# Local attention on eight cores: values skip a layer's step 0, and key norms and out-projections move ahead of the weighted sums

**Profiler page.** One profiled execution on the slowest core, in us unless ns is written; L12 is line 12 of the kernel. 1 busy time (PEld: TensorE's weight loads), 2 busy tenths in 40 slices (PEclk: granted clock), 3 DMA queues, 4 the chain that ended last, 5 costly groups with the idle time before them and its releaser, 6 DMA issues. The chain is left out here.

```text
span 976.8 us, 18332 instructions; the slowest of 8 cores (950.6 to 976.8 us)
## 1 busy us (share of the span) xinstructions
PE 804.1 (82%) x6391; PEld 439.9 (45%) x6391; DVE 619.9 (63%) x1630; ACT 536.8 (55%) x1514; POOL 207.3 (21%) x255
## 2 busy tenths in 40 slices
PE   2567799672999999996898889898889989879987
PEld 1366333320232333333455545554564556456566
DVE  4996578654777777713675576466746655664663
ACT  2311368500555555573786576566846656765782
POOL 0100100000120000000563055205503530640340
PEclk9788589755899999997999988997999798998896
DMA  4100040045100000000620161024206203410210
GB/s 116 35 1 1 10 155 0 12 66 62 25 1 1 2 2 1 2 1 10 170 68 21 41 158 42 17 77 114 53 2 162 54 17 85 108 30 17 56 29 6
DMA packets 31365, 44.63 MB, mean 46 GB/s; under 512 B 6995, under 2 KB 27062, under 8 KB 30374
## 3 DMA queue, kind: packets, MB, share of 16 engines
q1 hardware_dynamic: 29100, 42.72, 18.3%
q10 hardware_dynamic: 1470, 0.57, 0.3%
q0 software_dynamic: 704, 0.18, 0.1%
HBM read 20.48 MB, written 0.13 MB: 21 GB/s over the span
## 5 line engine op out<-in xcount | busy, mean ns | idle before, releaser
L927 DVE TENSOR_REDUCE part_max<-psum 128x1 f32<-128x512 f32 (+3 forms) x256 | 148.5, 635 | 56.4 <-PE psum L794 54.0
L915 ACT ACTIVATE weights<-psum 128x936 f32<-128x936 f32 (+3 forms) x128 | 109.6, 886 | 100.1 <-PE psum L823 76.5
L1298 ACT ACTIVATE probs<-psum,neg_max,q_scale 128x86 f32<-128x86 f32 (+5 forms) x320 | 130.8, 425 | 44.9 <-DVE neg_max L1380 44.8
L1351 DVE TENSOR_TENSOR products<-psum,tabs 128x464 f32<-128x464 f32 (+5 forms) x192 | 89.5, 526 | 50.1 <-ACT sq_k L1268 34.1
L1436 POOL TENSOR_TENSOR probs<-probs,inv_sums 128x344 f32<-128x344 f32 (+5 forms) x96 | 63.8, 665 | 113.1 <-DVE inv_sums L1389 77.2
L1139 PE MATMUL psum<-ys,w_qk 128*128 128x464 f32 (+5 forms) x192 | 77.7, 530 | 8.9 <-PEq L1467 6.5
L1216 PE MATMUL psum<-turned_sb,v_win 86*64 86x54 f32 (+5 forms) x1280 | 56.5, 231 | 31.2 <-DVE turned_sb L1397 30.5
L794 PE MATMUL psum<-k_all,q_all 49*128 49x512 bf16 (+3 forms) x256 | 62.4, 406 | 23.8 <-DVE part_max L927 20.4
L1151 PE MATMUL psum<-w_v,ys 128*86 128x512 f32 (+5 forms) x160 | 81.4, 634 | 0.0
L1397 DVE COPY turned_sb<-psum 86x512 f32<-86x512 f32 (+5 forms) x96 | 56.8, 591 | 30.4 <-PE psum L1201 30.2
L1216 PEld LDWEIGHTS psum<-turned_sb,v_win 86*64 86x64 f32 (+5 forms) x1280 | 50.2, 143 | 42.5 <-DVE turned_sb L1397 41.1
(11 more groups left out here) (240 smaller groups left out, 1528.3 us busy)
## 6 DMA issues: line engine op xcount, KB each, us to landing
w_qk<-in_w_qk SPq DMA_DIRECT2D x6, 1024.0 KB
swapped<-products SPq DMA_DIRECT2D x32, 116.0 KB, 2.3
swapped<-products SPq DMA_DIRECT2D x32, 108.0 KB, 2.3
swapped<-products SPq DMA_DIRECT2D x32, 98.0 KB, 2.2
w_v<-in_w_v SPq DMA_DIRECT2D x6, 512.0 KB
wo<-in_w_out SPq DMA_DIRECT2D x6, 512.0 KB
swapped<-products SPq DMA_DIRECT2D x32, 90.5 KB, 2.2
swapped<-products SPq DMA_DIRECT2D x32, 81.5 KB, 2.2
```

Of the source, the lines that this page charges most:

```text
L915: act.activation(r.weights[:, g % 4, :, q0:BT], r.pairs[g % 2][:, :, q0:BT], ACT.Exp).then_inc(sem.exp_done, 1)
L927: dve.tensor_reduce(r.part_max[:, half, qt, kb:kb + 1], slot_bank(slot)[:, 0:max_keys(qt, kb)], AX.X, ALU.max).then_inc(sem.slot_taken, 1)
L1298: e = act.activation(r.probs[:, n % 3, part, g * kc:(g + 1) * kc], s_ps[part][:, g * kc:(g + 1) * kc], ACT.Exp, bias=r.neg_max[:, n % 2, i ...
L1351: dve.tensor_tensor(r.products[:, n % 2, j, x0:WIN], bank[:, 0:WIN - x0], r.tabs[:, s, j, x0:WIN], ALU.mult).then_inc(sem.multiplied, 1)
```

**Old kernel.**

| | before |
|---|---|
| median of 3 runs | 971.61 us (968.89 to 974.79) |
| profiled execution, its own time | 979.23 us |
| span of its slowest core (core 1) | 976.8 us |
| spans of the 8 cores | 950.6 to 976.8 us |
| mean granted TensorE clock of core 1 | 0.890 |
| PE busy | 804.1 us (82%) |
| DVE busy | 619.9 us (63%) |
| ACT busy | 536.8 us (55%) |
| POOL busy | 207.3 us (21%) |

**Task.**

```python
def attn_layer(x, Wqkv, qs, ksc, Wo):            # 16 heads of 64, x: tokens x 128
    q, k, v = split(x @ Wqkv)
    q, k = l2norm(q) * qs, l2norm(k) * ksc
    q = q * cos * scale + rotate_half(q) * sin * scale
    k = k * cos * inv + rotate_half(k) * sin * inv
    out = local_attention(q, k, v)               # windows of 32, each also sees the one before
    return out @ Wo
...
for i in range(6):
    x = attn_layer(shift_tokens(x), Wqkv[i], q_scale[i], k_scale[i], Wo[i]) + x
    x = ffn_layer(shift_tokens(x), ...) + x
```

**Modification.** In each layer the value projections are set in steps -4 to -1 and 1 to 4 (8 chunks), or -4 to -1, 1 and 2 (6 chunks); step 0 has none. In every step the key norms of unit t+4 and the out-projections run between `score` and `attend`, and no longer after the second turn; the query norms stay at the end of the step. The last of the eight out-projections moves to a step of its own, 9, behind the last weighted sums. ScalarE and VectorE copy the values in the steps in which TensorE makes them, as before.

```diff
--- before.py
+++ after.py
@@ -1080,12 +1080,14 @@
     mask = slice(sum(LAYERS[i].cols for i in range(l)), sum(LAYERS[i].cols for i in range(l + 1)))
     STEPS = range(-4, UNITS + 1)
 
+    VALUE_STEPS = (-4, -3, -2, -1, *range(1, lay.chunks - 3))
+
     def values_in(t):
 
-        return range(min(VS, 2 * (t + 4)), min(VS, 2 * (t + 4) + 2))
+        return range(2 * VALUE_STEPS.index(t), 2 * VALUE_STEPS.index(t) + 2) if t in VALUE_STEPS else ()
 
     def values_by(t):
-        return (v_done + min(VS, 2 * (t + 5))) // 2
+        return (v_done + 2 * sum(i <= t for i in VALUE_STEPS)) // 2
 
     def there(u):
         return 0 <= u < UNITS
@@ -1102,7 +1104,7 @@
         return l * (UNITS + 1) + t
 
     OUT_ORDER = (*range(1, UNITS), 0)
-    OUT_IN = {4: (1, 2), 5: (3, 4), 6: (5,), 7: (6,), 8: (7, 0)}
+    OUT_IN = {4: (1, 2), 5: (3, 4), 6: (5,), 7: (6,), 8: (7,), 9: (0,)}
 
     def v_bank(j):
         return (t_ps, o_ps)[j % 2]
@@ -1139,14 +1141,13 @@
                     pe.matmul(bank[:, 0:WIN - x0], r.w_qk[s][:, i, u * P:(u + 1) * P], r.ys[:, x0:WIN], start=True, stop=True
                               ).then_inc(sem.projected, 1)
 
-            def project_values(j):
+            def project_values(j, t):
                 half, c = j // lay.chunks, j % lay.chunks
 
                 if j >= 2:
                     pe.wait_ge(sem.v_copied[j % 2], (v_done + j) // 2)
-                u = j // 2 - 4
-                if u > 0:
-                    pe.wait_ge(*((sem.turned_copied, 2 * unit(u)), (sem.out_copied, slot(u)))[j % 2])
+                if t > 0:
+                    pe.wait_ge(*((sem.turned_copied, 2 * unit(t)), (sem.out_copied, slot(t)))[j % 2])
                 first = k0 + c * qc
                 pe.matmul(v_bank(j)[0:kc, :], r.ys[:, first:first + kc], r.w_v[s][:, half * BT:(half + 1) * BT], start=True, stop=True
                           ).then_inc(sem.v_made, 1)
@@ -1234,20 +1235,21 @@
                 if there(t + 4):
                     project(t + 4, range(2))
                 for j in values_in(t):
-                    project_values(j)
+                    project_values(j, t)
                 if there(t):
                     turn(t, 0)
                 if there(t + 2):
                     score(t + 2)
+                if there(t + 4):
+                    norms_k(t + 4)
+                project_out(t)
                 if t >= 0:
                     attend(t)
                 if there(t):
                     turn(t, 1)
                 if there(t + 4):
-                    norms_k(t + 4)
-                project_out(t)
-                if there(t + 4):
                     norms_q(t + 4)
+            project_out(UNITS + 1)
 
         @block.scalar
         def _(act):
```

**Effect.** Run time went up by 1.1%.

| | before | after |
|---|---|---|
| median | 970.25 us (964.32 to 974.79, 4 runs) | 983.33 us (976.00 to 985.85, 4 runs) |
| ratio after to before | | 1.0108 (95% interval 1.0059 to 1.0157) |
| profiled execution, its own time | 979.23 us | 984.71 us |
| PE busy on its slowest core | 804.1 us | 825.9 us |
| PE busy on core 4 | 779.0 us | 815.5 us |

The instructions are the same ones, but TensorE is busy for longer on every core, by 5.0 to 39.2 us: most of that is their pace. In the profiled execution after, cores 0 and 1 ran at a granted clock of 0.81 for 141.6 us; the rows here are therefore those of core 4, and the sums per core leave out every core that shows 0.81. In some executions one die runs for longer, at a lower clock, than the other (the kernel before once took 1016.01 us, with four cores at 0.79), and the ratios leave those out.

A forecast was written before the change was run, and what follows sets the result against it. TensorE was taken to set the pace in steps 0 to 3, standing still mostly ahead of the weighted sums and transposes. From 971.6 us, order -13, values +2 and clock -2 gave about 959 us, range 946 to 971.

The forecast's parts named there:

- the new order gains 13 us: Key norms and out-projections run inside TensorE's wait ahead of the weighted sums: some 2.2 us a layer, 13 us in six.
- Steps 6 and 7 were to gain 1.6 us a layer: In late steps the out-projection fills the wait ahead of the weighted sums: 1.6 us in steps 6 and 7 together.
- Steps 0 to 3 were to gain 0.3 us each: Key norms ahead of the weighted sums run inside the wait there: 0.3 us gained in each of steps 0 to 3.
- The loss at a layer's end: At the layer's end one out-projection no longer covers ScalarE's last copy: 0.6 us lost a layer.
- moving the values loses 2 us: Step 0 gains 1.5 us without the values, a later step takes 1.88 us back: 0.4 us lost a layer, 2 in all.
- half clock: a gain of 2 us: Behind step 0's idle time, most low-clock stretches stay with little less idle time there; 2 us of gain counted.
- The way to the other side that was named: Low clock in spared layers, twice 5 us; values delay step 4 or 2 by 1.9 us; about 979 us; chance 0.10.

**Why the prediction was wrong.**

The forecast was 959 us, 1.3% faster; the kernel took 983.33 us, 1.1% slower, a ratio of 1.0108 (1.0059 to 1.0157).

**Main cause.** Without the value projections TensorE stands for longer in step 0 of a layer (3.18 us instead of 2.34 in the old order, 2.31 instead of 1.51 in the new one), and more often works at half clock (1.2 of 2.4 GHz) afterwards; the new order, which was to pay for that, gained nothing. With the values moved alone the kernel was 2.1% slower (1.0126 to 1.0298), and its six layers 11.5 us longer per core: 86.0 us of their 518.3 ran at half clock, against 59.7 of 506.8 before. If half clock costs half its time, those 26.3 us cost 13.2, and without them the layers would have been 1.7 us shorter; at 0.41 us per us, as the cores of one kernel differ among themselves, they cost 10.8. With two matmuls that nobody reads put into step 0 the same kernel was only 0.5% slower than before (1.0010 to 1.0089). In the full change the same filler took half clock in steps 0 to 3 from 21.6 to 2.6 us a core and the six layers from 516.3 to 507.4 us, over the cores that never ran at a third clock, 0.81; a ratio could not be had for that kernel. Against the kernel before, the full change adds 9.5 us to the six layers; 9.4 of them came when the values were moved on top of the new order.

**Step "the new order gains 13 us": wrong.** The order alone gave a ratio of 0.9997 (0.9953 to 1.0040), and at full clock its layers were by that estimate 3.8 us longer. Of the 13 us, 7 were to come from steps 0 to 3 and 6 from the steps behind them. Steps 0 to 3 did get 12.3 us shorter (192.3 to 180.0, over six layers), though with 15.2 us less at half clock in them; but from step 4 to the last out-projection the layers got 6.2 us longer (118.2 to 124.4), and their feed-forward parts 4.3 us (76.1 to 80.4).
- Steps 6 and 7 were to gain 1.6 us a layer. All turns share one PSUM bank, so there are two waits in a step: the sums wait for VectorE to copy the first turn, and the next step's first turn waits for it to copy the second. The out-projection stood in the second wait and was moved into the first. From the sums of step 6 to those of step 7 the first layer took 3.97 us before and 3.97 us after; the 0.82 us ahead of the sums had become 0.83 us ahead of the turn. From step 5 to step 6 it took 5.12 us before and 3.97 after, but 0.73 of that is one out-projection less in between. Step 4, whose two out-projections now stand ahead of its sums, paid for it: from the sums of step 3 to those of step 4 the first layer took 4.95 us before and 6.60 with the order alone.
- Steps 0 to 3 were to gain 0.3 us each. In the first layer steps 2 and 3 took 8.37 and 8.44 us before and 8.38 and 8.45 after: 0.26 of the 0.34 us of idle time left the record and the durations around it grew. With the order alone, step 2 of the shorter layers gained 0.2 to 0.6 us, and step 0 gained 0.3 to 0.8 us in every layer (medians of the cores at full clock there).
- The loss at a layer's end was foreseen, at 0.6 us; 0.46 to 0.60 us were measured.
- The key norms' move was worth taking, mostly for another reason. Alone it made the kernel 0.9% faster (ratio 0.9910, 0.9860 to 0.9960), with a full-clock sum only 0.3 us shorter than before: 21.8 us less at half clock. The out-projections' move gave that back: on top of the norms, half clock in the feed-forward parts went from 14.9 to 36.7 us and the full-clock sum rose by 4.1 us.

**Step "moving the values loses 2 us": right in size as far as the schedule goes.** On top of the new order it cost 0.3 us at full clock (1.9 with 0.41). Step 0 became 0.6 to 0.9 us shorter (cores at full clock there), not 1.5, since the scores, the key norms and the sums each met a new wait; in exchange the four shorter layers absorbed much of the 1.9 us in waits that step 2 had anyway. In the first two layers step 4 took it bare and was 2.0 and 1.9 us longer.

**Step "half clock: a gain of 2 us": wrong.** It came to a loss of 5.4 us at one half (10.8 us more at half clock; 4.4 us at 0.41), beside 4.1 us of schedule (5.1). The half-clock stretches behind step 0 were taken as given, as long as the idle time hardly changed, and against the kernel before that is what happened: 2.34 us of idle time in a step 0 before and 2.31 after, 20.3 us of half clock in steps 0 to 3 before and 21.6 after. But the new order by itself had brought them down to 1.51 and 5.1 us. Leaving the values out of step 0 on top of it took half clock in the six layers from 52.2 to 70.5 us, 9.1 us of time at one half and 7.5 at 0.41, out of the 9.4 us by which the sum rose; that is where the 1.1% comes from. And the forecast never looked at the feed-forward parts, where the net surplus stands: 23.4 us at half clock before, 42.1 after. Core 4 had run the first layer's at full clock (duration of its 24 up-projections 4.62 us) and now ran it at 0.69 (6.33 us). Why those parts went to half clock stays open: with the order alone and the last two out-projections put back behind the last sums, it was gone from the second layer on all eight cores (8 of 8 before that), but the ratio stayed at 1.0000 (0.9937 to 1.0063).

**The way to the other side that was named** ended at 979 us: low clock because the fillers left step 0, and a later step delayed by 1.9 us in six layers. Its first half was the cause, and the first two layers' step 4 showed its second. It was given a chance of 0.10.

The Trainium skill, in "TensorE: Matmul & The Clock Gate", section "A second HAM failure mode: psum-queue depth-cycling", tells of a kernel in which cycling through PSUM banks leaves TensorE idle for short moments between groups of matmuls, and its clock swings for that. The traces agree in part: with the values moved alone, the longest pause ahead of the half-clock stretch, 2.28 us, was a wait for VectorE's copy out of the bank that the turned weights go through, but the one of 1.22 us ahead of it was for ScalarE's exponentials.

**What to carry to other kernels.**

Before work is moved out of a place where the engine waits, look at the granted clock behind that place: filler work can be worth more for the clock than for its own time, and here two useless matmuls a layer bought 1.6% where the values had been moved alone. Split a reordering that fills a wait into its pieces and ask of each what it was covering where it stood; of the two moved here, the key norms gained 0.9% and the out-projections gave it back. Sum idle time and half-clock time apart: idle time fell from 62.9 to 57.4 us a core while the kernel got slower.

**What the hardware did that was not expected.**

- Nearly the same idle time, in other pieces, had another clock behind it. In step 0 of the first layer TensorE stood for 0.20, 1.22, 0.75 and 0.51 us on core 4 in the full change, and for 1.86 and 0.90 us in the kernel before, and no core went to half clock in steps 0 and 1. With the values moved alone it was 0.20, 1.22 and 2.28 us, followed on core 4 by 8 us at 0.51; with two unread matmuls ahead of the turns only the 2.28 us were left, and still all eight cores went to half clock.
- The granted clock has a value besides 1.0 and 0.5: in four of the eight profiled executions some cores ran at 0.81, for 131 to 159 us in the six layers. In the one after, it was cores 0 and 1 of a die and not its cores 2 and 3.
- Idle time that vanished from the record did not always vanish from the clock on the wall: steps 2 and 3 of the first layer kept their 8.4 us when 0.26 us of recorded idle time went away.
